# GpSimd's gathers of node rows and home rows take 128 indices instead of 125

### What is the reference?

```python
N, D, H, E = 3125, 256, 8, 100000
x = x + gnn(layernorm(x), stack([src, dst]))
x = x + moe(layernorm(x))

def gnn(x, edges):
    src, dst = edges, plus one self edge per node
    h = x @ w_in + b_in
    for l in range(2):
        xn = layernorm(h, ln1_g[l], ln1_b[l])
        q, k, v = xn @ wq[l] + bq[l], xn @ wk[l] + bk[l], xn @ wv[l] + bv[l]
        scores = einsum('ehd,ehd->eh', q[dst], k[src]) * scale
        attn = softmax of scores over the edges of each dst
        agg = segment_sum(attn * v[src], dst)      # 0 for nodes without edges
        h = h + agg @ wo[l] + bo[l]
        h = h + gelu(layernorm(h, ...) @ w1[l] + b1[l]) @ w2[l] + b2[l]
    return h
```

### Which lines change?

Both kinds of gather now write and index all 128 partitions: the index tables, the staging tile and the destinations are 128 partitions high, and the last three indices, zeroed once, fetch row 0 of their table into partitions that nobody reads. The computation on 125 partitions stays as it was, as does all that ScalarE does.

```diff
@@ tiles
-        home_ix = sb("home_ix", [TN, NT], U32)
-        stage_h = sb("stage_h", [TN, BT], U32)
+        home_all = sb("home_ix", [P, NT], U32)
+        home_ix = home_all[0:TN]
+        stage_h = sb("stage_h", [P, BT], U32)
@@
-        home = part(BT * MC, TN).rearrange("p (j c) -> p j c", j=BT)
+        home_rows = part(BT * MC).rearrange("p (j c) -> p j c", j=BT)
+        home = home_rows[0:TN]
@@
-        n_rows = spare(NT * P, TN).bitcast(I32).rearrange("p (t e) -> p t e", t=NT)
+        n_rows_all = spare(NT * P).bitcast(I32).rearrange("p (t e) -> p t e", t=NT)
+        n_rows = n_rows_all[0:TN]
@@
-        n_kbu = spare(NT, TN).bitcast(U32)
+        n_kbu_all = spare(NT).bitcast(U32)
+        n_kbu = n_kbu_all[0:TN]
@@ GpSimd, node_rows
-                    gps.indirect_dma_start(out=n_rows[:, t, :], out_offset=None, in_=ql_rows,
-                                           in_offset=bass.IndirectOffsetOnAxis(ap=n_kbu[:, t:t + 1], axis=0)).then_inc(S["rows_in"], 16)
+                    gps.indirect_dma_start(out=n_rows_all[:, t, :], out_offset=None, in_=ql_rows,
+                                           in_offset=bass.IndirectOffsetOnAxis(ap=n_kbu_all[:, t:t + 1], axis=0)).then_inc(S["rows_in"], 16)
@@ GpSimd, homes
-                    gps.tensor_copy(stage_h[:, :], home_ix[:, bass.ds(it * BT, BT)]).then_inc(S["ix_staged"], 1)
+                    gps.tensor_copy(stage_h[:, :], home_all[:, it * BT:(it + 1) * BT]).then_inc(S["ix_staged"], 1)
@@
-                        gps.indirect_dma_start(out=home[:, j, :], out_offset=None, in_=agg_d[0:NB * P, :],
+                        gps.indirect_dma_start(out=home_rows[:, j, :], out_offset=None, in_=agg_d[0:NB * P, :],
@@ VectorE, start
             vec.memset(half[:, :], -0.5)
+            vec.memset(home_all[:, :], 0)
+            vec.memset(n_kbu_all, 0)
```

### Where does the old version spend its time?

How to read it: one execution, slowest core, us unless ns; L and a number is a source line. 1 busy time by engine, 2 the same in 40 slices (tenths; PEclk the granted TensorE clock), 3 DMA queues, 4 the chain that set the end, 5 groups by cost and what they waited for, 6 DMA issues and landing times. The chain is left out here.

```text
span 3264.3 us, 27855 instructions
## 1 busy us (share of the span) xinstructions
PE 2241.0 (69%) x7207; PEld 1516.4 (46%) x7207; DVE 2452.2 (75%) x3909; ACT 1345.5 (41%) x3936; POOL 1874.0 (57%) x1978
## 2 busy tenths in 40 slices
PE   7746666666666666799946666656566666699798
PEld 4424444443443333566724343433343444577676
DVE  5778888988888888445358888888888888455233
ACT  3434445444544444222234544454444444222222
POOL 6167777777777776311057777777777776321000
PEclk9866677767676777899977777677777766799899
DMA  5377788778777778324167788877877777332111
GB/s 152 108 204 237 244 244 245 249 242 245 244 244 243 244 244 240 85 71 114 50 194 238 243 244 247 245 245 245 243 243 245 244 244 238 79 80 56 45 32 40
DMA packets 249744, 623.45 MB, mean 191 GB/s; under 512 B 50258, under 2 KB 105777, under 8 KB 249592
## 3 DMA queue, kind: packets, MB, share of 16 engines
q0 software_dynamic: 149904, 471.38, 48.8%
q1 hardware_dynamic: 99688, 150.30, 14.8%
HBM read 526.66 MB, written 94.78 MB: 190 GB/s over the span
## 5 line engine op out<-in xcount | busy, mean ns | idle before, releaser
L820 POOL DMA_INDIRECT ring<-kv_table,stage_ix x1760 | 1672.9, 951 | 592.3 <-issue 526.3
L1108 PE MATMUL bank<-ring,hot_w 128*128 128x272 f32 x1760 | 716.7, 547 | 507.1 <-DVE ring L2099 455.4
L1095 PE MATMUL bank<-qs,hot_q 128*128 x1760 | 689.6, 535 | 358.2 <-DVE ring L2070 301.9
L1108 PEld LDWEIGHTS bank<-ring,hot_w 128*128 128x128 f32 x1760 | 420.3, 260 | 783.4 <-DVE ring L2099 611.0
L2070 DVE TENSOR_TENSOR ring<-ring,bank 128x1024 f32<-128x1024 f32 x440 | 532.6, 1211 | 278.9 <-DMA ring<-kv_table,stage_ix 248.4
L1095 PEld LDWEIGHTS bank<-qs,hot_q 128*128 128x128 f32 x1760 | 448.0, 265 | 509.7 <-issue 419.0
L2075 DVE TENSOR_REDUCE s<-ring 128x32 f32<-128x1024 f32 x440 | 532.8, 1211 | 4.3
L1339 ACT ACTIVATE hot_q<-pos_b,row_of 128x128 f32<-128x128 bf16 x880 | 301.0, 392 | 26.0 <-DVEq L2058 16.6
L2087 DVE TENSOR_TENSOR bank<-ring,bank 128x512 f32<-128x512 f32 x420 | 287.1, 684 | 0.0
L2084 DVE TENSOR_TENSOR ring<-ring,bank 128x512 f32<-128x512 f32 x420 | 283.1, 674 | 0.0
L2099 DVE TENSOR_TENSOR ring<-ring,bank 128x512 f32<-128x512 f32 x420 | 281.3, 670 | 0.0
(11 more groups left out here) (346 smaller groups left out, 2427.3 us busy)
## 6 DMA issues: line engine op xcount, KB each, us to landing
agg_d<-stage_o SPq DMA_DIRECT2D x108, 544.0 KB, 4.4
ring<-kv_table,stage_ix POOLq DMA_INDIRECT x1760, 3.8
pos_b<-rel_d SPq DMA_DIRECT2D x54, 256.0 KB, 5.5
kv_table<-ring SPq DMA_DIRECT2D x50, 224.0 KB
h_dram<-ring SPq DMA_DIRECT2D x15, 560.0 KB
ring<-h_dram SPq DMA_DIRECT2D x15, 560.0 KB
ring<-in_x_dram SPq DMA_DIRECT2D x10, 560.0 KB
ring<-kv_table SPq DMA_DIRECT2D x10, 560.0 KB
```

The lines of the kernel that those rows point to most:

```text
L820: gps.indirect_dma_start(out=chunk[:, par * G + i, j, :], out_offset=None, in_=table, in_offset=bass.IndirectOffsetOnAxis(ap=stage_ix[:, p ...
L1095: mm = ten.matmul(q_bank(third, i)[:, 0:QC], hot_q[:, i % 4, a * P:(a + 1) * P], qs[:, bass.ds(t * QC + a * QC, QC)], start=(a == 0), stop ...
L1108: mm = ten.matmul(b_acc[i % 2][:, lo - OWN:MC], hot_w[:, i % 4, :], chunk[:, s, j, lo:ROW], start=(j == 0), stop=(j == QD // 2 - 1), skip_ ...
```

### How fast was the old version?

| what | value |
|---|---|
| time, median of 3 (lowest, highest) | 3270.64 us (3269.99, 3272.89) |
| profiled execution: time, span | 3266.09 us, 3264.3 us |
| TensorE busy (share of the span) | 2241.0 us (69%) |
| VectorE busy | 2452.2 us (75%) |
| ScalarE busy | 1345.5 us (41%) |
| GpSimd busy | 1874.0 us (57%) |
| GpSimd, edge gathers (line 820) | 1672.9 us |
| GpSimd, home gathers (line 773) | 64.7 us |
| GpSimd, node gathers (line 718) | 31.9 us |

### What was predicted before the run?

The opening was taken as bound by GpSimd's 25 node gathers, with VectorE and TensorE behind them. Opening 5.5 + home gathers 0.9 - extra rows and memsets 0.1 = 6.3 us, giving 3264.3 us, range 3260.5 to 3268.5.

### Faster or slower?

The edit hardly moved the run time (-0.14%).

| kernel | median, us (lowest to highest, runs) | ratio to before, 95% interval |
|---|---|---|
| before | 3272.52 (3269.64 to 3275.90, 22) | 1 |
| changed | 3268.08 (3264.02 to 3270.88, 22) | 0.9986 (0.9980 to 0.9993) |

The changed kernel is 4.4 us faster, 0.14%. Two later series of the same kernel, each with its own runs of before, gave 0.9975 (0.9966 to 0.9984) and 0.9981 (0.9972 to 0.9990). Weighted by their intervals the three give 0.9982, about 5.9 us. The ratios are the recorded ones and need not equal the quotient of the medians; a gain in us that is given with an interval is worked out from the ratio.

What follows compares the result with a forecast made beforehand.

Steps and rivals of the forecast that it cites:

- The price goes by the count, 128 costs 0.95 us: GpSimd's node and home gathers: price goes by count of indices, 1.21 us at 125, 0.95 at 128.
- The opening passes on 5.5 us: Opening: 25 node gathers take 6.5 us less of GpSimd; VectorE carries perhaps 5.5 us to the edge stage.
- hardly idle afterwards: VectorE in the opening, after its 5.73 us wait for the last node gather: hardly idle, so it keeps perhaps 5.5 us.
- Homes 0.9 us: First home gather of each layer's update: twice 0.3 us, or up to 1 us each; 0.9 in the sum.
- The 8.89 us before the second batch is worth nothing: Wait before the second batch: passes while TensorE works on the first batch's up-projection, so worth nothing.
- The rival, that 128 indices cost as much here as 125 and that the three extra copies of row 0 harm: Both gathers: price goes by table and rows, 128 costs the same or 3% more; 3272 us; within 0.2% had 0.47.

### Why the total was right and its parts were not

The measured time, 3268.08 us, lies in the range of 3260.5 to 3268.5 us that was given, 3.8 us above the forecast and 0.4 us below the upper end. The kernel got 4.4 us faster in the series that counts (5.9 us over three series), where 6.3 was forecast. But the sum was 5.5 us for the opening and 0.9 us for the home gathers, and the traces show nearly the reverse: about 3.8 us from the home gathers (thirteen traces), and between 1.9 us gained and 1.6 us lost in the opening, 0.6 us gained in the mean of seven. One term was far too large and the other far too small; that the total came near is luck.

**The main cause.** A gather of 125 indices costs GpSimd more than one of 128 (1.21 against 0.95 us) and lands later behind its instruction (3.15 us against 2.0 in the second update). The landing of the first home rows is what each of the two updates starts with: from the copy of their indices to VectorE's first use it took 5.91 and 4.87 us before, 4.38 and 3.46 us after, and none of thirteen traces departs from that by more than 0.4 us. With the home gathers alone at 128 the kernel took 3265.23 us against 3267.65, 0.7 to 6.5 us less by the ratio. With the node gathers alone it took 3264.35, 1.0 to 6.9 us less, so the timed runs alone don't say which half is the larger; the traces do.

**"The price goes by the count, 128 costs 0.95 us": right at 128, and the rule behind it only in part.** The forecast took the price of a wide gather, 0.95 us, over from the edge gathers, and both changed gathers fell to it. (A gather of 125 takes 1.21 us in the timeline; the means of the two groups before, 1.28 and 1.29 us, hold some slower ones, and they fell by the same 0.25.) With gathers of other counts added at the end of the changed kernel, the price went by the count divided by its largest divisor that is at most 16: 127 indices cost 2.55 us, 126 cost 0.98, 113 cost 2.36, and 121 cost 1.00. The Trainium skill states a rule with this divisor for the number of DMA engines that a DMA is split over, on its page "DMA: Bandwidth & Descriptors", section "Why a DMA increments its semaphore by 16 and not by 1", and by that rule 125 indices run on 5 engines and 128 on 16. The packets counted here, 640 for five gathers of 125 and 240 for five of 128, change with the same divisor; which engines carried them no view of these traces shows, so that fewer engines are why the 125 land later is likely and not shown.

**"The opening passes on 5.5 us" to the edge stage: this step failed.** GpSimd did issue its last node gather 6.4 us earlier in the first trace (5.0 to 6.6 us in seven traces, against the mean of three with 125 node indices). VectorE reached the edge stage only 0.6 us earlier on average. Three things took the rest:

1. The last gather landed later behind its issue: 4.9 us (70.47 to 75.36 us) instead of 3.1 (76.89 to 79.99). VectorE went on 3.2 to 4.8 us earlier instead of 5.7. Why that landing is slower wasn't tried; the DMA engines were busier behind it, 0.73 to 1.04 of the time from 71 to 75 us, where they were at 0.23 and 0.13 behind the last gather of the kernel before, from 78 to 80 us. Where VectorE was only 3.2 to 3.9 us ahead, 1.2 to 1.6 us had been lost by 55 us, before it used any gathered row.
2. TensorE, no longer held up, had reached its next wait early and idled 4.9 to 5.65 us for VectorE. Its granted clock then stood at 0.50, the lower level of 1.2 GHz, for all or nearly all of the next eight matmul records, and they took 3.4 to 3.75 us instead of 1.96. In the kernel before the low stretch lay ahead of these matmuls (0.50 from 90 to 98 us), and TensorE still stood ready 0.53 us before VectorE. In two of the seven traces four matmuls at 111 us were slow as well, 3.0 us instead of 1.88. What VectorE was ahead, 4.0 us at 95 us, was 1.7 us at 116 us on average, 3.1 in one trace and 1.2 to 1.9 in six. With 20 unread matmuls in that idle time the eight took 1.99 us, but four matmuls at 111 us then took 3.41 us instead of 1.88 and took the gain back.
3. In three of the seven traces the last batch was hit as well. In the first trace of the change the matmuls of its first two tiles took 3.62 and 2.03 us at a granted clock of 0.50 that ended within the second, where the kernel before has 1.88 for each at 1.00, and the edge gathers began at 182.8 us, later than the 181.1 of before. VectorE had waited for nothing there before; now it waited 2.64 us. The trace that was 3.1 us ahead at 116 us lost half of it here (3.06 and 2.23 us).

The forecast had looked for VectorE's and ScalarE's idle time ahead of 88 us and called VectorE "hardly idle afterwards". The trace of before already showed it idle 1.9 to 4.0 us at a time for TensorE's chain at 107, 117, 121, 128 and 137 us. An engine that waits for another one again and again keeps only as much of its lead as the other one follows it with.

The Trainium skill's page "TensorE: Matmul & The Clock Gate", Part 1, says that the clock depends on how busy the engine has recently been and that where it changes differs between runs of the same kernel. The traces agree: three of the change itself begin the edge gathers at 182.8, 179.4 and 180.0 us, with low stretches at different places.

**"Homes 0.9 us": mis-sized.** The forecast counted 0.3 us a layer for GpSimd's shorter instruction, and up to 1 us if the rows also landed sooner. They landed sooner in both updates: the two stretches shrank by 1.4 us each, 2.9 in all. Another 0.9 us by which the updates are shorter on average is not traced to an instruction; it can be TensorE's clock, which differs between traces: the first up-projection took 19.81 us in the kernel before at a granted clock of 0.86, 18.38 at 0.93 with only the home gathers at 128, and between 19.2 and 19.7 in four traces of the changed kernel.

**"The 8.89 us before the second batch is worth nothing": right.** It became 7.00 us, and TensorE went through the up-projection meanwhile in either kernel.

**The rival, that 128 indices cost as much here as 125 and that the three extra copies of row 0 harm, fell:** the price dropped to 0.95 us for both tables, and the kernel got faster.

What stays open: with the node gathers alone at 128 the ratio was 0.9988 (0.9979 to 0.9997), 3.9 us in the middle, where the opening of its own trace was 1.3 us shorter. The lower end of that interval fits the traces, and its upper end would even fit the forecast's 5.5 us; it is the openings in the traces that speak against that. The edge stages differ by 2 to 4 us between traces of one kernel, so single traces can't close the gap. For the whole change the means of the traces give 3.8 + 0.6 = 4.4 us, where the three series give 5.9. Also open is what places the low stretches of TensorE's clock in the opening.

### What carries over to other kernels?

Give an indirect DMA a number of rows that has a divisor near 16, best a multiple of 16: padding 125 indices to 128 with zeros saved 0.26 us of GpSimd each time and made the first gather of an update land 1.0 to 1.2 us sooner behind its instruction, while 127 would have cost 2.55 us. Look first for the gathers whose landing an engine on the path awaits; there the landing is worth more than the instruction. And when an engine is let go earlier, follow the next few waits behind it: TensorE, ahead of time, idled 5 us and came back at its low clock, which ate over half of a lead of 4 us within 20 us.

### What did the runs show that had not been expected?

- One index fewer can be much dearer than three fewer: 128, 127, 126, 125 indices cost GpSimd 0.95, 2.55, 0.98 and 1.21 us. It is 13 ns for each unit of the count divided by its largest divisor up to 16, for rows of 1088 bytes, and the same 0.26 us between 125 and 128 for rows of 512 bytes, with fewer packets.
- Keeping TensorE busy for 4.57 us until less than 1 us before the matmuls that matter was followed by the full clock in one kernel (1.99 us) and by the low one in another (3.64 us).
- The opening took one of two lengths, 179.4 to 180.0 us (five traces) or 182.8 us (two), with the same node gathers. Being early didn't decide it: of the three traces in which VectorE got to the fourth batch's projection first (94.4 to 94.5 us, against 95.3 to 96.0), two have the longer opening and one has 179.6 us.
- Openings of one kernel part by 1.6 us within the first 55 us, before any gathered row is used, and with them the places at which TensorE's clock is low.
